# Clamps and reciprocals of the weight maxima: from VectorE to GpSimd

## The chip, the cores and the metric

The kernel runs on 8 cores of one Trainium2 chip, the same program on each. Core c takes 128 of the 1024 rows of x (four cores to each of two batches) and the whole context and all weights. Nothing passes between cores. The metric is the time on the device of the slowest core, in microseconds (us).

## The reference

```python
x = x + matmul(fake_quant(layernorm(x)), fake_quant(ctx))   # 8 bit, scale and zero point given
y = rmsnorm(layernorm(x)) * rmsnorm_weight
s = maximum(max(abs(y), axis=-1) / 127, 1e-8);   q  = clip(round(y / s), -127, 127)
ws = maximum(max(abs(W), axis=1) / 127, 1e-8);   Wq = clip(round(W / ws), -127, 127)   # for Wg, Wu, Wd
h = silu((q @ Wgq.T) * s * wsg.T) * ((q @ Wuq.T) * s * wsu.T)
q2, s2 quantized from h as q, s from y
out = x + (q2 @ Wdq.T) * s2 * wsd.T
```

D is 1024, the hidden width I is 2752, and the weights arrive in float32. Each row of a weight has a scale of its own, so each row needs its largest magnitude, a clamp from below, and a reciprocal, and is then multiplied and rounded to 8 bit on the chip.

## The kernel before

The work is cut by weight rows. The gate and up weights come as 22 tiles of 128 rows (the last has 64), gate and up side by side, 1 MB a tile, through 6 buffers. The down weights come as 8 tiles of 128 output rows by 2752, into the space that the transposed gate/up weights leave. All transfers are issued by SyncE in a fixed order; a gate/up load waits until GpSimd has rounded the tile 6 places before it (L234), and a down load until TensorE has projected with the chunk whose space it takes (L250).

There is no scheduler: the order on every engine is written out by hand, and semaphores join them. A gate/up tile passes these engines:

- VectorE, `weights(i)` (L485 to L492): the largest magnitude of gate and up per row (L489, a TENSOR_REDUCE to 128x2), then the reciprocal (L492). The clamp costs nothing here, as the tile is read with a padding column that holds the smallest allowed value.
- GpSimd, `round_w(i)` (L283): waits for `w_coef`, the reciprocal's semaphore, and rounds gate and up to int8 in two instructions (L288).
- TensorE transposes the int8 pairs as 16-bit words (L669) into one of 3 PSUM slots, ScalarE copies them out as bfloat16 (L335), and TensorE projects (L738) chunk by chunk. A chunk is 4 tiles, 512 columns; there are 6 chunks, 0 to 5, the last of 192 columns.

The scales of a chunk are applied to the projected values: for chunks 0 to 2 GpSimd multiplies the gate (L295), for the others VectorE does (L502); ScalarE computes the silu (L378), GpSimd multiplies it with the up scales (L301), and VectorE forms the hidden values (L510) and their maximum (L515). On GpSimd these multiplies stand between roundings, the one for chunk 0 behind the rounding of tile 8.

A down tile j passes VectorE, `d_max(j)` (L580, maximum to 128x1), `d_clamp(j)` (L585, a reduction over the maximum and a column that holds the smallest allowed value) and `d_invert(j)` (L589); then GpSimd, `round_d(j, g)` (L308) in two parts of 1536 and 1216 columns; then TensorE (L669), ScalarE (L335) and TensorE (L755). The silu multiplies of chunks 3, 4 and 5 stand on GpSimd behind the roundings (0, 0), (0, 1) and (1, 0). When the hidden values are all there, VectorE computes their scale (L593 to L595) and rounds the first part of them (L598). The last down tile, `LAST` = 7, comes in four transfers, and VectorE rounds its first part itself (L645). `finish` (L607, L610) scales and adds the result, and three stores follow.

Of the kernel before, what the change touches and what calls it, by code (L numbers as in the profile page):

```python
# [24 lines left out]
P = 128  # L25
# [8 lines left out]
def build_program(D, SK, I):  # L34
# [30 lines left out]
    def rows(i):  # L65
        return P if i < IT - 1 else I_LAST
# [12 lines left out]
    with ExitStack() as ctx:  # L79
# [184 lines left out]
        @block.gpsimd  # L264
        def _(pool):
            pool.memset(ident16[:, :], 0.0).then_inc(ident_made, 1)
            pool.memset(ident32[:, :], 0.0).then_inc(ident_made, 1)
            pool.memset(ones16[:, :], 1.0).then_inc(ident_made, 1)
            pool.wait_ge(ident_made, 3)
            for m in (ident32, ident16):  # L270
                pool.affine_select(out=m[:, :], in_=m[:, :], compare_op=ALU.not_equal, fill=1.0, base=0,
                                   pattern=[[-1, P]], channel_multiplier=1).then_inc(ident_made, 1)
            for slots in (w_slots, early_slots):
                for col in (PAD - 1, PAD + 2 * D):
                    pool.memset(slots[:, :, col:col + 1], SCALE_MIN * Q_MAX7).then_inc(pads_set, 1)
            pool.memset(d_part[:, :, :], SCALE_MIN * Q_MAX7).then_inc(parts_set, 1)

            def finish_ctx(k):
                pool.wait_ge(c_rounded, k + 1)
                pool.tensor_scalar(ctx_q[:, k, :], ctx_int[:, k % CI, :], -CENTRE, 1.0, ALU.add, ALU.mult)\  # L280
                    .then_inc(c_made, 1)

            def round_w(i):  # L283
                pool.wait_ge(w_coef, i + 1)
                if i >= WQ:
                    pool.wait_ge(tp_filled, turn_no["w", i - WQ] + 1)
                for n in range(2):
                    pool.tensor_scalar(w_int[0:rows(i), i % WQ, n * D:(n + 1) * D], w_floats(i)[:, n * D:(n + 1) * D],  # L288
                                       w_inv[0:rows(i), i, n:n + 1], Q_MAX7, ALU.mult, ALU.mult).then_inc(w_rounded, 1)

            def gate(c):
                cols = chunk_cols(c)
                pool.wait_ge(gate_copied, c + 1)
                pool.wait_ge(row_read, row_no["w", c, 0] + 1)
                pool.tensor_tensor(g_buf[:, c % 2, 0:cols], g_buf[:, c % 2, 0:cols], w_rows[:, c % 2, 0, 0:cols], ALU.mult)\  # L295
                    .then_inc(gate_lin, 1)

            def weigh_silu(c):
                cols = chunk_cols(c)
                pool.wait_ge(gate_act, c + 1)  # L300
                pool.tensor_tensor(g_buf[:, c % 2, 0:cols], g_buf[:, c % 2, 0:cols], w_rows[:, c % 2, 1, 0:cols], ALU.mult)\  # L301
                    .then_inc(silu_made, 1)

            def round_d(j, g):
                pool.wait_ge(d_coef, j + 1)
                if j > 1:
                    pool.wait_ge(tp_filled, turn_no["d", j - 2, g] + 1)
                pool.tensor_scalar(d_int[:, j % 2, part_cols(g)], d_stage[j][:, part_cols(g)], d_inv[:, j:j + 1], Q_MAX7,  # L308
                                   ALU.mult, ALU.mult).then_inc(d_rounded if j < LAST else d_last_rounded[g], 1)

            for b in range(KS // 2):
                finish_ctx(2 * b)
                finish_ctx(2 * b + 1)
                round_w(b)
            for i in range(KS // 2, IT):
                round_w(i)
                if i >= 2 * PER and i % PER == 0 and i // PER - 2 < POOL_GATES:
                    gate(i // PER - 2)
                if i >= 2 * PER and i % PER == 2:
                    weigh_silu(i // PER - 2)  # L320
            silu_after = {(0, 0): NCH - 3, (0, 1): NCH - 2, (1, 0): NCH - 1}
            for j in range(LAST):
                for g in range(len(parts)):
                    round_d(j, g)
                    if (j, g) in silu_after:
                        weigh_silu(silu_after[j, g])
            round_d(LAST, 1)


        @block.scalar  # L330
        def _(act):
# [100 lines left out]
            for j in range(Q2_AFTER + 1):  # L432
                for g in range(len(parts)):
                    empty_d(j, g)
                    if (j, g) == (0, 1):
                        silu(NCH - 1)

            act.wait_ge(h_coef, 1)
# [20 lines left out]
        def _(dve):  # L459
# [24 lines left out]
            def weights(i):  # L484
                if i == 0:  # L485
# [2 lines left out]
                with_pads = w_slot[i % WS][0:rows(i), PAD - 1:PAD - 1 + 2 * (D + 1)].rearrange("p (n d) -> p n d", n=2)  # L488
                nc.vector.tensor_reduce(w_amax[0:rows(i), i, :], with_pads, AX_X, ALU.max,  # L489
                                        apply_absolute_value=True).then_inc(w_maxed, 1)  # L490
                dve.wait_ge(w_maxed, i + 1)
                nc.vector.reciprocal(w_inv[0:rows(i), i, :], w_amax[0:rows(i), i, :]).then_inc(w_coef, 1)  # L492

            def gate(c):
                cols = chunk_cols(c)
# [87 lines left out]
            def d_clamp(j):
                dve.wait_ge(d_maxed, j + 1)
                nc.vector.tensor_reduce(d_amax[:, j:j + 1], d_part[:, j, 0:2], AX_X, ALU.max).then_inc(d_clamped, 1)  # L585

            def d_invert(j):
                dve.wait_ge(d_clamped, j + 1)
                nc.vector.reciprocal(d_inv[:, j:j + 1], d_amax[:, j:j + 1]).then_inc(d_coef, 1)  # L589
# [21 lines left out]


            d_max(0)
            d_clamp(0)
            d_invert(0)
            d_max(1)
            gate(NCH - 2)
            d_clamp(1)
            hidden(NCH - 3)
            d_invert(1)  # L620
            hidden_max(NCH - 3)
            gate(NCH - 1)
            d_max(2)
            d_clamp(2)
            hidden(NCH - 2)
            d_invert(2)
            hidden_max(NCH - 2)
            hidden(NCH - 1)
            hidden_max(NCH - 1)
            hidden_scale()  # L630
            for j in range(3, LAST):
                d_max(j)
                d_clamp(j)
                d_invert(j)
            for n in range(4):
                dve.wait_ge(d_last_in[n], 16)
                nc.vector.tensor_reduce(d_part[:, LAST, n:n + 1], d_stage[LAST][:, n * I // 4:(n + 1) * I // 4], AX_X, ALU.max,
                                        apply_absolute_value=True).then_inc(d_maxed, 1)
            dve.wait_ge(d_maxed, LAST + 4)
            nc.vector.tensor_reduce(d_amax[:, LAST:KD], d_part[:, LAST, :], AX_X, ALU.max).then_inc(d_clamped, 1)  # L640
            d_invert(LAST)

            dve.wait_ge(d_coef, KD)
            dve.wait_ge(tp_filled, turn_no["d", LAST - 2, 0] + 1)
            nc.vector.tensor_scalar(d_int[:, LAST % 2, part_cols(0)], d_stage[LAST][:, part_cols(0)], d_inv[:, LAST:KD],  # L645
                                    Q_MAX7, ALU.mult, ALU.mult).then_inc(d_last_rounded[0], 1)
# [11 lines left out]
        def _(pe):  # L658
# [97 lines left out]
                                                start=(k == 0), stop=(k == 2 * IB - 1))  # L756
                last.then_inc(down_mm, 1)

            pe.wait_ge(ident_made, 5)
            pe.wait_ge(prm_in, 16)  # L760
            for k in range(KD):
                last = nc.tensor.transpose(gu_flat[:, k * P:(k + 1) * P], prm[:, 4 + k:5 + k].to_broadcast([P, P]),
# [75 lines left out]
```

## Time and profile before

| | us |
|---|---|
| median of 3 runs | 145.91 (145.1 to 146.9) |
| the profiled execution | 146.24 |
| its spans on the 8 cores | 140.2 to 143.7 |
| the longest span | 143.7 (core 6) |
| the core of the page | 143.5 (core 1) |

A span runs from the first to the last instruction of a core. In the rows below PE is TensorE, PEld its weight loads, DVE VectorE, ACT ScalarE, POOL GpSimd and SP SyncE; L12 is line 12 of the kernel. A row of a timeline gives the start, the length, the engine and line, the operation with its tiles and shapes, and in brackets the idle time of the engine before it and what ended it.

### The profile page before, as it was taken

How to read it: one execution, taken by the hardware profiler on the slowest of the kernel's cores; microseconds unless marked ns; L12 is line 12 of the kernel's file. 1: busy time of each engine (PE TensorE's matmuls, PEld its weight loads, DVE VectorE, ACT ScalarE, POOL GpSimd, SP SyncE). 2: the span in 40 equal slices, each digit the busy share in tenths (PEclk: the TensorE clock that was granted, in tenths of full speed). 3: DMA queues.
4: the chain of work that ended last, by engine and by line, in shares of the span. 5: the costliest groups of instructions: out<-in, count | busy, mean ns of one | idle time of the engine just before them, and what ended most of it. 6: DMA issues, size and time to landing. Idle time of an engine off the chain costs nothing.

```text
span 143.5 us, 2250 instructions; the slowest of 8 cores (140.2 to 143.7 us)
## 1 busy us (share of the span) xinstructions
PE 79.8 (56%) x655; PEld 51.9 (36%) x655; DVE 106.8 (74%) x130; ACT 96.4 (67%) x87; POOL 90.9 (63%) x90
## 2 busy tenths in 40 slices
PE   1301476574840169945675576559833057888571
PEld 1200222222320046523342342335433047787571
DVE  1058343342698999999998797599999799999592
ACT  4204958476859625899788788769427259799850
POOL 3000478394960189569999999975594866888500
PEclk9999997768685555999999999999965555999998
DMA  4799999999999999999999999999999999700012
GB/s 20 191 303 340 338 297 340 322 363 333 338 343 340 345 322 251 308 322 297 299 327 317 327 322 260 259 408 308 322 319 312 347 335 318 270 8 5 2 73 75
DMA packets 5995, 39.20 MB, mean 273 GB/s; under 512 B 800, under 2 KB 1056, under 8 KB 1824
## 3 DMA queue, kind: packets, MB, share of 16 engines
q1 hardware_dynamic: 5984, 39.07, 85.0%
q8 instruction: 5, 0.08, 0.2%
q14 instruction: 6, 0.05, 0.1%
HBM read 38.54 MB, written 0.52 MB: 272 GB/s over the span
## 4 chain that ended last, share of the span: by engine, by line
DMA 27%; PE 17%; DVE 17%; issue 12%; POOL 11%; ACT 9%; SPq 4%; DVEq 1%; POOLq 0%; ACTq 0%
DMA w_words<-ctx 19%; POOL w_int L288 9%; DMA w_slots<-w_gate_up 8%; ACT wdT L335 6%; PE tp L669 5%; DVE w_amax L489 5%; PE y_acc L755 4%; PE gu L738 3%; DVE d_part L580 2%; SPq L235 2%; DVE x_t L546 1%; DVE h L510 1%; DVE wdT L651 1%; DVE w_slots L598 1%; PE row_ps L697 1%
## 5 line engine op out<-in xcount | busy, mean ns | idle before, releaser
L489 DVE TENSOR_REDUCE w_amax<-w_slots 128x2 f32<-128x2050 f32 (+1 forms) x16 | 36.6, 2288 | 13.7 <-DMA w_slots<-w_gate_up 13.4
L335 ACT ACTIVATE w_words<-tp 128x2048 bf16<-128x2048 int8 (+1 forms) x22 | 40.4, 1835 | 8.8 <-PE tp L669 8.5
L288 POOL TENSOR_SCALAR w_int<-w_slots,w_inv 128x1024 int8<-128x1024 f32 (+1 forms) x32 | 35.4, 1119 | 2.0 <-DVE w_inv L492 1.6
L308 POOL TENSOR_SCALAR w_slots<-w_words,d_inv 128x1216 int8<-128x1216 f32 (+1 forms) x15 | 22.3, 1500 | 8.8 <-DVE d_inv L589 5.6
L669 PE MATMUL tp<-ident,w_int 128*128 128x128 f16 (+1 forms) x176 | 17.7, 235 | 17.7 <-POOL w_int L288 17.6
L669 PEld LDWEIGHTS tp<-ident,w_int 128*128 128x128 f16 (+1 forms) x176 | 12.4, 106 | 29.0 <-issue 28.4
L580 DVE TENSOR_REDUCE d_part<-w_words 128x1 f32<-128x2752 f32 x7 | 21.1, 3014 | 0.0
L335 ACT ACTIVATE wdT<-tp 128x1536 bf16<-128x1536 int8 (+2 forms) x15 | 18.6, 1349 | 3.1 <-PE tp L669 3.1
L280 POOL TENSOR_SCALAR wdT<-wdT 128x1024 bf16<-128x1024 uint8 x8 | 8.3, 1043 | 19.5 <-ACT wdT L349 19.2
L288 POOL TENSOR_SCALAR w_int<-wdT,w_inv 128x1024 int8<-128x1024 f32 x12 | 13.3, 1120 | 8.0 <-DVE w_inv L492 8.0
L489 DVE TENSOR_REDUCE w_amax<-wdT 128x2 f32<-128x2050 f32 x6 | 13.7, 2289 | 3.9 <-DMA wdT<-w_gate_up 3.9
L349 ACT ACTIVATE wdT<-w_words,prm,cst 128x1024 uint8<-128x1024 f32 x8 | 9.6, 1233 | 7.3 <-DMA w_words<-ctx 7.3
L669 PE MATMUL tp<-ident,w_slots 128*128 128x128 f16 (+1 forms) x99 | 9.1, 250 | 8.3 <-DVE w_slots L598 7.0
L738 PE MATMUL gu<-w_words,qT 128*128 128x512 bf16 x48 | 13.0, 408 | 0.0
L362 ACT ACTIVATE w_rows<-row_ps 128x512 f32<-128x512 f32 (+3 forms) x15 | 8.1, 540 | 6.4 <-PE row_ps L697 4.0
L738 PE MATMUL y_acc<-w_words,qT 128*128 128x512 bf16 (+1 forms) x48 | 10.5, 354 | 2.9 <-DVE h L510 2.9
L755 PE MATMUL y_acc<-wdT,q2T 128*128 128x128 bf16 (+1 forms) x154 | 10.9, 232 | 1.6 <-ACT wdT L335 1.1
L717 PE MATMUL gu<-wdT,ones 128*128 128x512 bf16 x16 | 7.2, 543 | 7.1 <-POOL wdT L280 7.0
L669 PEld LDWEIGHTS tp<-ident,w_slots 128*128 128x128 f16 (+1 forms) x99 | 7.8, 117 | 9.0 <-issue 8.9
L755 PEld LDWEIGHTS y_acc<-wdT,q2T 128*128 128x128 bf16 (+1 forms) x154 | 9.8, 104 | 2.2 <-issue 2.2
L669 PE MATMUL tp<-ident,wdT 128*128 128x128 f16 x8 | 1.2, 299 | 14.8 <-ACT wdT L388 8.7
L697 PE MATMUL row_ps<-ident,w_amax 128*128 128x128 f32 (+1 forms) x44 | 8.1, 304 | 1.2 <-ACT w_rows L362 1.0
(98 smaller groups left out, 109.6 us busy)
## 6 DMA issues: line engine op xcount, KB each, us to landing
w_slots<-w_gate_up SPq DMA_DIRECT2D x15, 1024.0 KB, 12.2
w_words<-w_down SPq DMA_DIRECT2D x7, 1376.0 KB, 18.7
wdT<-w_gate_up SPq DMA_DIRECT2D x6, 1024.0 KB, 10.7
w_words<-ctx SPq DMA_DIRECT2D x4, 1024.0 KB, 19.0
w_words<-w_down SPq DMA_DIRECT2D x4, 344.0 KB, 16.9
x_t<-x SPq DMA_DIRECT2D x1, 512.0 KB, 6.4
w_slots<-w_gate_up SPq DMA_DIRECT2D x1, 512.0 KB, 11.0
out<-yw SPq DMA_DIRECT2D x1, 256.0 KB, 2.0
```

The costliest lines, as they stand in the source:

```text
L280: pool.tensor_scalar(ctx_q[:, k, :], ctx_int[:, k % CI, :], -CENTRE, 1.0, ALU.add, ALU.mult)\
L288: pool.tensor_scalar(w_int[0:rows(i), i % WQ, n * D:(n + 1) * D], w_floats(i)[:, n * D:(n + 1) * D], w_inv[0:rows(i), i, n:n + 1], Q_MAX7, ...
L308: pool.tensor_scalar(d_int[:, j % 2, part_cols(g)], d_stage[j][:, part_cols(g)], d_inv[:, j:j + 1], Q_MAX7, ALU.mult, ALU.mult).then_inc(d ...
L335: nc.scalar.activation(dst, turned(n, blocks, width, dt), ACT.Copy, bias=bias).then_inc(tp_emptied, 1)
L349: nc.scalar.activation(ctx_int[:, k % CI, :], ctx_pair[k // 2][:, k % 2 * D:(k % 2 + 1) * D], ACT.Identity, bias=prm[:, 3:4], scale=cst[:, ...
L362: nc.scalar.activation(dst, row_ps[:, 0:dst.shape[1]], ACT.Copy, scale=1.0 / Q_MAX7).then_inc(row_read, 1)
L489: nc.vector.tensor_reduce(w_amax[0:rows(i), i, :], with_pads, AX_X, ALU.max, apply_absolute_value=True).then_inc(w_maxed, 1)
L580: nc.vector.tensor_reduce(d_part[:, j, 0:1], d_stage[j], AX_X, ALU.max, apply_absolute_value=True).then_inc(d_maxed, 1)
L669: last = nc.tensor.transpose(tp[0:cols, n % TPS, b * P:b * P + part], words[:, at:at + cols], ident16[0:part, 0:part])
L697: last = nc.tensor.transpose(row_ps[:, b * P:b * P + part], column.to_broadcast([part, P]), ident32[0:part, 0:part])
L738: ins = nc.tensor.matmul(gate_up[c][:, n, 0:cols], qT[:, k, :], wT[c][:, n, k, :], start=(k == 0), stop=(k == KD - 1))
L755: last = nc.tensor.matmul(y, q2T[0:pair_rows(k), k, :], wdT[0:pair_rows(k), k, j * P:(j + 1) * P], start=(k == 0), stop=(k == 2 * IB - 1))
```

## The change

GpSimd gets a constant tile `less_one` of -1.0. In front of each rounding of a gate/up tile it computes `w_inv` itself, as the maxima to the power of -1, and waits for the result. For the down tiles 0 to 6 it clamps the maximum with a `tensor_scalar` and takes the power, both ahead of the first part's rounding and each followed by a wait. VectorE's reciprocals L492 go, and so do its clamps and reciprocals of the down tiles 0 to 6. The last down tile stays with VectorE, with a semaphore of its own (`d_last_coef`), and VectorE waits there for GpSimd's last clamp.

```diff
+        less_one = sb("less_one", [P, 2], F32)
...
+        d_last_coef = sem("d_last_coef")
...
+            pool.memset(less_one[:, :], -1.0).then_inc(ident_made, 1)
+            pool.wait_ge(ident_made, 4)
...
             def round_w(i):
+                pool.wait_ge(w_maxed, i + 1)
+                pool.tensor_tensor(w_inv[0:rows(i), i, :], w_amax[0:rows(i), i, :], less_one[0:rows(i), :], ALU.pow)\
+                    .then_inc(w_coef, 1)
                 pool.wait_ge(w_coef, i + 1)
...
             def round_d(j, g):
-                pool.wait_ge(d_coef, j + 1)
+                if j < LAST and g == 0:
+                    pool.wait_ge(d_maxed, j + 1)
+                    pool.tensor_scalar(d_amax[:, j:j + 1], d_part[:, j, 0:1], SCALE_MIN * Q_MAX7, None, ALU.max)\
+                        .then_inc(d_clamped, 1)
+                    pool.wait_ge(d_clamped, j + 1)
+                    pool.tensor_tensor(d_inv[:, j:j + 1], d_amax[:, j:j + 1], less_one[:, 0:1], ALU.pow).then_inc(d_coef, 1)
+                pool.wait_ge(*((d_coef, j + 1) if j < LAST else (d_last_coef, 1)))
...
             def weights(i):
...
-                dve.wait_ge(w_maxed, i + 1)
-                nc.vector.reciprocal(w_inv[0:rows(i), i, :], w_amax[0:rows(i), i, :]).then_inc(w_coef, 1)
...
-            d_clamp(0)
-            d_invert(0)
...
             for j in range(3, LAST):
                 d_max(j)
-                d_clamp(j)
-                d_invert(j)
...
             dve.wait_ge(d_maxed, LAST + 4)
+            dve.wait_ge(d_clamped, LAST)
             nc.vector.tensor_reduce(d_amax[:, LAST:KD], d_part[:, LAST, :], AX_X, ALU.max).then_inc(d_clamped, 1)
-            d_invert(LAST)
+            dve.wait_ge(d_clamped, KD)
+            nc.vector.reciprocal(d_inv[:, LAST:KD], d_amax[:, LAST:KD]).then_inc(d_last_coef, 1)
```

GpSimd, from the tiles 19 and 20 to the first part of down tile 1, before (`w_int` is the rounded gate/up tile, `w_slots` its source or, with `w_words` as the source, the rounded down tile; `g_buf` holds a chunk's gate or silu values):

```order
L288 TENSOR_SCALAR w_int<-w_slots,w_inv 128x1024 x4
L288 TENSOR_SCALAR w_int<-w_slots,w_inv 64x1024 x2
L308 TENSOR_SCALAR w_slots<-w_words,d_inv 128x1536
L301 TENSOR_TENSOR g_buf<-g_buf,w_rows 128x512
L308 TENSOR_SCALAR w_slots<-w_words,d_inv 128x1216
L301 TENSOR_TENSOR g_buf<-g_buf,w_rows 128x512
L308 TENSOR_SCALAR w_slots<-w_words,d_inv 128x1536
```

GpSimd at the same place after the change, from tile 20 on (`less_one` marks a power, `d_amax<-d_part` a clamp):

```order
L288 TENSOR_TENSOR w_inv<-w_amax,less_one 128x2
L294 TENSOR_SCALAR w_int<-w_slots,w_inv 128x1024 x2
L288 TENSOR_TENSOR w_inv<-w_amax,less_one 64x2
L294 TENSOR_SCALAR w_int<-w_slots,w_inv 64x1024 x2
L313 TENSOR_SCALAR d_amax<-d_part 128x1
L316 TENSOR_TENSOR d_inv<-d_amax,less_one 128x1
L320 TENSOR_SCALAR w_slots<-w_words,d_inv 128x1536
L307 TENSOR_TENSOR g_buf<-g_buf,w_rows 128x512
L320 TENSOR_SCALAR w_slots<-w_words,d_inv 128x1216
L307 TENSOR_TENSOR g_buf<-g_buf,w_rows 128x512
L313 TENSOR_SCALAR d_amax<-d_part 128x1
L316 TENSOR_TENSOR d_inv<-d_amax,less_one 128x1
```

Each pair of roundings now has a power ahead of it, and the first silu multiply (L301 before, L307 after) stands behind a clamp and a power more.

VectorE, from the rounding of the hidden values over the down tiles 3 and 4, before (`d_part` is the maximum, `d_amax` the clamped one, `d_inv` the reciprocal):

```order
L598 TENSOR_SCALAR w_slots<-h,m 128x1536
L580 TENSOR_REDUCE d_part<-w_words 128x1
L585 TENSOR_REDUCE d_amax<-d_part 128x1
L589 RECIPROCAL d_inv<-d_amax 128x1
L580 TENSOR_REDUCE d_part<-w_words 128x1
```

VectorE at the same place after the change, up to the rounding of the last down tile:

```order
L600 TENSOR_SCALAR w_slots<-h,m 128x1536
L590 TENSOR_REDUCE d_part<-w_words 128x1 x4
L631 TENSOR_REDUCE d_part<-w_words 128x1 x4
L635 TENSOR_REDUCE d_amax<-d_part 128x1
L637 RECIPROCAL d_inv<-d_amax 128x1
L641 TENSOR_SCALAR w_slots<-w_words,d_inv 128x1536
```

The four maxima of the down tiles 3 to 6 now follow each other directly, and only the last tile keeps its clamp and reciprocal on VectorE.

## Rows read from the trace of the kernel before

**Rows 1.** The page's head and busy time of each engine (share of the span).

```profile
span 143.5 us, 2250 instructions; the slowest of 8 cores (140.2 to 143.7 us)
...
PE 79.8 (56%) x655; PEld 51.9 (36%) x655; DVE 106.8 (74%) x130; ACT 96.4 (67%) x87; POOL 90.9 (63%) x90
```

**Rows 2.** Spans of the cores.

```profile
core 1: 143.5 us, clock 0.855
...
core 6: 143.7 us, clock 0.843
```

**Rows 3.** Core 1, busy time (and instructions) by stretch, DMA share last but one.

```profile
62.10:98.80 36.70, 23.27 (x178) 12.88 (x176) 31.52 (x30) 31.20 (x26) 35.92 (x32) 1.00 1.00 313
...
114.10:135.60 21.50, 15.62 (x213) 14.37 (x213) 19.27 (x20) 19.19 (x16) 16.02 (x11) 0.81 0.49 168
```

**Rows 4.** Core 1, timeline of GpSimd: start, length, what, idle time before.

```profile
49.73 2.21 POOL L288 TENSOR_SCALAR w_int<-wdT,w_inv 128x1024 int8<-128x1024 f32 x2 [7.99 <-DVE w_inv L492]
...
62.13 1.27 POOL L295 TENSOR_TENSOR g_buf<-g_buf,w_rows 128x512 f32<-128x512 f32 x1 [2.71 <-DVE w_inv L492]
...
96.60 2.20 POOL L288 TENSOR_SCALAR w_int<-w_slots,w_inv 64x1024 int8<-64x1024 f32 x2 [0.26 <-DVE w_inv L492]
102.15 1.54 POOL L308 TENSOR_SCALAR w_slots<-w_words,d_inv 128x1536 int8<-128x1536 f32 x1 [3.34 <-DVE d_inv L589]
```

**Rows 5.** Core 1, timeline of VectorE around tile 5 and the first w_down tiles.

```profile
46.94 2.29 DVE L489 TENSOR_REDUCE w_amax<-wdT 128x2 f32<-128x2050 f32 x1
49.33 0.17 DVE L492 RECIPROCAL w_inv<-w_amax 128x2 f32<-128x2 f32 x1
...
98.44 3.01 DVE L580 TENSOR_REDUCE d_part<-w_words 128x1 f32<-128x2752 f32 x1
...
101.92 3.02 DVE L580 TENSOR_REDUCE d_part<-w_words 128x1 f32<-128x2752 f32 x1
...
105.51 0.74 DVE L510 SCALAR_TENSOR_TENSOR h<-y_acc,s_act,g_buf 128x512 f32<-128x512 f32 x1
```

**Rows 6.** Core 1, timeline of GpSimd at the start: a wait for itself.

```profile
1.34 0.20 POOL L268 MEMSET ones<- 128x128 bf16 x1
1.75 0.54 POOL L271 TENSOR_SCALAR_AFFINE_SELECT ident<-ident 128x128 f32<-128x128 f32 x2 [0.20 <-POOL ones L268]
```

**Rows 7.** Core 1, GpSimd's groups by form: busy us, mean ns.

```profile
L301 POOL TENSOR_TENSOR g_buf<-g_buf,w_rows 128x512 f32<-128x512 f32 x5 | 6.3, 1270 | 0.3 <-ACT g_buf L378 0.3
...
L301 POOL TENSOR_TENSOR g_buf<-g_buf,w_rows 128x192 f32<-128x192 f32 x1 | 0.6, 588 | 2.4 <-ACT g_buf L378 2.4
```

**Rows 8.** Core 1, VectorE's groups by form.

```profile
L492 DVE RECIPROCAL w_inv<-w_amax 128x2 f32<-128x2 f32 x21 | 3.5, 166 | 2.6 <-DVE w_amax L489 0.5
...
L502 DVE TENSOR_TENSOR g_buf<-y_acc,w_rows 128x512 f32<-128x512 f32 x1 | 0.7, 681 | 0.0
```

**Rows 9.** Core 1, timeline of GpSimd in the last stage.

```profile
119.50 2.80 POOL L308 TENSOR_SCALAR w_slots<-w_words,d_inv 128x1536 int8<-128x1536 f32 x2 [2.54 <-PE tp L669]
...
129.95 2.80 POOL L308 TENSOR_SCALAR w_slots<-w_words,d_inv 128x1536 int8<-128x1536 f32 x2 [0.69 <-DVE d_inv L589]
```

**Rows 10.** Core 1, timeline of VectorE in the last stage.

```profile
115.74 3.00 DVE L580 TENSOR_REDUCE d_part<-w_words 128x1 f32<-128x2752 f32 x1
...
119.20 3.02 DVE L580 TENSOR_REDUCE d_part<-w_words 128x1 f32<-128x2752 f32 x1
```

**Rows 11.** Core 1, timeline of ScalarE in the last stage.

```profile
122.77 12.47 ACT L335 ACTIVATE wdT<-tp 128x1536 bf16<-128x1536 int8 x10 [0.86 <-PE tp L669]
```

**Rows 12.** The page's DMA issues: KB each, median us to landing.

```profile
w_slots<-w_gate_up SPq DMA_DIRECT2D x15, 1024.0 KB, 12.2
```

**Rows 13.** Core 1, timeline of GpSimd while the context is loaded.

```profile
21.75 2.17 POOL L280 TENSOR_SCALAR wdT<-wdT 128x1024 bf16<-128x1024 uint8 x2 [1.00 <-ACT wdT L349]
...
28.53 2.17 POOL L280 TENSOR_SCALAR wdT<-wdT 128x1024 bf16<-128x1024 uint8 x2 [2.29 <-ACT wdT L349]
...
35.07 1.04 POOL L280 TENSOR_SCALAR wdT<-wdT 128x1024 bf16<-128x1024 uint8 x1 [2.05 <-ACT wdT L349]
```

More of the change, by code:

```diff
@@ L268, in _ @@
             pool.memset(ones16[:, :], 1.0).then_inc(ident_made, 1)
-            pool.wait_ge(ident_made, 3)
+            pool.memset(less_one[:, :], -1.0).then_inc(ident_made, 1)
+            pool.wait_ge(ident_made, 4)
             for m in (ident32, ident16):
@@ L434, in _ @@
                     empty_d(j, g)
-                    if (j, g) == (0, 1):
+                    if (j, g) == (0,1):
                         silu(NCH - 1)
@@ L581, in d_max @@
                                         apply_absolute_value=True).then_inc(d_maxed, 1)
[L583 to L589, printed above, removed]
             def hidden_scale():
@@ L613, in _ @@
             d_max(0)
-            d_clamp(0)
-            d_invert(0)
             d_max(1)
             gate(NCH - 2)
-            d_clamp(1)
             hidden(NCH - 3)
-            d_invert(1)
             hidden_max(NCH - 3)
@@ L623, in _ @@
             d_max(2)
-            d_clamp(2)
             hidden(NCH - 2)
-            d_invert(2)
             hidden_max(NCH - 2)
@@ L639, in _ @@
             dve.wait_ge(d_maxed, LAST + 4)
+            dve.wait_ge(d_clamped, LAST)
             nc.vector.tensor_reduce(d_amax[:, LAST:KD], d_part[:, LAST, :], AX_X, ALU.max).then_inc(d_clamped, 1)
-            d_invert(LAST)
-            dve.wait_ge(d_coef, KD)
+            dve.wait_ge(d_clamped, KD)
+            nc.vector.reciprocal(d_inv[:, LAST:KD], d_amax[:, LAST:KD]).then_inc(d_last_coef, 1)
+            dve.wait_ge(d_last_coef, 1)
             dve.wait_ge(tp_filled, turn_no["d", LAST - 2, 0] + 1)
@@ L757, in down @@
                 last.then_inc(down_mm, 1)
-            pe.wait_ge(ident_made, 5)
+            pe.wait_ge(ident_made, 6)
             pe.wait_ge(prm_in, 16)
```

## The prediction

> **What bounds the kernel now.** I read the page's head first. No engine is full: VectorE works 74% of the span, ScalarE 67%, GpSimd 63% [rows 1]. The page is of core 1, 143.5 us; the longest span is core 6's, 143.7 [rows 2]. I work on core 1, whose GpSimd has least to spare of the long cores, and come back to core 6 at the end. An average over the span says little, so next I read the busy time by stretch. From 62.1 to 98.8 us GpSimd works 35.92 of 36.70 us while VectorE works 31.52 and ScalarE 31.20 [rows 3]: here GpSimd is the bound, rounding the gate/up tiles 9 to 21. The DMA share is 1.00 in the same stretch, so the DMA engines never run dry, but they are several tiles ahead: a load of 1 MB lands 12.2 us after its issue [rows 12], and at 313 GB/s [rows 3] one takes 3.35 us, so about 8.9 us of lateness at the issue can pass before a tile comes later.
>
> The timeline of GpSimd then shows where the stretch begins and what room stands behind it. It begins with the multiply of chunk 0 at 62.13; the last rounding starts at 96.60 and lasts 2.20; the first w_down tile follows at 102.15, after 3.34 us of waiting for VectorE's reciprocal [rows 4]. This wait is the only large reserve. Last I read the final stage, 114.1 to 135.6: VectorE is busy 19.27 and ScalarE 19.19 of 21.50 us, GpSimd 16.02 [rows 3]. VectorE's maxima run at a period of 3.46 us there [rows 10], GpSimd's roundings at (129.95 - 119.50)/3 = 3.48 [rows 9], and ScalarE does ten copies in 12.47 us without a gap [rows 11]. The output waits for these copies.
>
> **What the change removes.** 22 reciprocals of 166 ns [rows 8] go from VectorE, and seven clamps and seven reciprocals of the w_down tiles. In the stretch that GpSimd bounds this hides behind GpSimd and is worth nothing. At the first w_down tile VectorE saves 101.92 - (98.44 + 3.01) = 0.47 us [rows 5]; in the last stage about 3.46 - 3.00 = 0.46 for each of four tiles [rows 10], beside ScalarE's copies, which do not get shorter. I count it at nothing, with a rival for the case that it counts.
>
> **What it adds.** In front of each rounding GpSimd does a power of 128x2 values and then waits for its own result, because the rounding reads it. Call the power p and the cost of one tile U = p + wait. The wait is read where GpSimd waits for itself at the start: the memset ends at 1.54, the select starts at 1.75, 0.20 us idle [rows 6]. VectorE's wait for itself is shorter, 49.33 - (46.94 + 2.29) = 0.10 [rows 5]; that is the lower end. I take 0.20, GpSimd's own row.
>
> The power is not in the trace. From below: GpSimd's multiply takes 1270 ns for 512 columns and 588 for 192 [rows 7], so 2.13 ns a column and 588 - 192 x 2.13 = 179 ns at no columns. A power of two columns should not be under p = 0.18. From above: as dear as the 512-column multiply, p = 1.27. Two rows stand between. VectorE does the multiply of 512 columns in 681 ns [rows 8], so GpSimd takes 1.87 times as long; its reciprocal times that is 0.31. But a power is no single operation, and I give its arithmetic as much as the fixed part: p = 0.36, my choice, much nearer the lower end since the tile has two columns. So U = 0.56.
>
> **The sum on core 1, in terms of p.** (1) Tile 5: before, the maximum ends at 46.94 + 2.29 = 49.23 and GpSimd starts at 49.73 [rows 4, 5], with a step of 0.23 from the reciprocal's end (49.50). After, the power starts at 49.46 and the rounding at 49.46 + U, that is U - 0.27 later. The chunk-0 multiply at 62.13 waits for the chain of TensorE and ScalarE behind that tile; I take it as late by the same.
> (2) From there GpSimd has 35.92 us of work [rows 3] and 13 powers, and is done at 62.13 + U - 0.27 + 35.92 + 13U = 97.78 + 14U = 105.6. The first w_down maximum is ready at 101.45 [rows 5]; with the step, the 3.34 us of waiting are used up from U = 0.28 on.
> (3) Then come the clamp (0.18, the fixed part), its wait (0.20), the power p and its wait (0.20). The first w_down rounding starts at 97.78 + 14(p + 0.20) + 0.58 + p = 101.16 + 15p, before at 102.15.
> (4) Behind it come the 1.54 us rounding and the 1.27 us multiply of chunk 3, and VectorE's L510 waits for that multiply. Before, the multiply was done by about 104.92 and L510 began at 105.51 [rows 4, 5, 7]: 0.5 us to spare after a step of 0.1. L510 is then late by 101.16 + 15p - 102.15 - 0.5 = 15p - 1.49, and all up to the scale of the hidden layer with it: TensorE's last projection, the transposes, ScalarE's copies and silu. Inside this piece GpSimd's second clamp and power lie in the idle time ahead of its last silu multiply.
> (5) Last stage: the maximum of tile 3 ends at 118.74 [rows 10]; with 0.23 + 0.18 + 0.20 + p + 0.20 the rounding starts at 119.55 + p, before at 119.50. From then on GpSimd's period is 2.80 + 0.58 + p = 3.38 + p. Tile 6 starts at 119.55 + p + 3(3.38 + p) = 129.69 + 4p against 129.95 [rows 9]. ScalarE's last of ten copies begins near 122.77 + 12.47 - 1.25 = 134.0 and the rounding before it ended at 132.75; about 0.6 of that goes to the transposes (my estimate), so 0.6 is spare. Late by 4p - 0.26 - 0.6 = 4p - 0.86.
>
> Together 19p - 2.35; at p = 0.36 it is 4.5 us. Core 1 goes from 143.5 to 148.0, the longest span from 143.7 to 148.0, which is 4.3 more. The profiled execution took 146.24 us, 2.5 more than its longest span, so it becomes 150.5; the median shown, 145.91, lies 0.33 below it: 150.2. Core 6 waited 2.6 us more for its last loads and so has more room; core 1 or one like it ends last.
>
> The DMA engines do not run dry: the last gate/up loads are issued on GpSimd's roundings, by then late by up to 7 x 0.56 + 0.29 = 4.2 us, under the 8.9 above. The w_down loads stand behind them on SyncE's queue and come later by as much, into a queue that is still full.
>
> **The rivals.** *The power is cheap.* With p = 0.18 the sum is 1.1 us, 0.9 over the longest span: 146.8, no change that can be told. With the short wait of 0.10 it is 1.8 less, 145.0. For it: two columns only. Against it: the arithmetic would have to be free. It decides below p = 0.28.
> *The power is dear.* At p = 0.8 the sum gives 12.9 us, 158.6; at p = 1.27 it gives 21.8, 167.5. The DMA would then follow GpSimd too. For it: GpSimd computes a power by program. Against it: nothing this small in the trace costs so much.
> *The first power is slow.* GpSimd's first call of a power, at tile 0, could stall while its code is fetched; the rows show no such start for the operations that they hold. GpSimd idles 1.00, 2.29 and 2.05 us between the context steps behind that tile [rows 13], 5.3 in all, and three powers with their waits take 3 x 0.56 = 1.7 of it. So a stall decides from 3.6 us on; one of twice that leaves the attention 3.6 us late: 153.8. The Trainium skill says (GPSIMD Engine Reference, section 2.1 on instruction dispatch) that a first call into newly loaded GpSimd code waits some 6 us for the load; by that figure the time would be 152.6, an estimate, and no run here shows whether it holds for a power.
> *VectorE's relief counts.* If U stays under 0.28, GpSimd is not late at the first w_down tile, VectorE's 0.47 there and 4 x 0.46 in the last stage all reach the end and a further 0.4 with the clamps between: 2.7 us less, 143.2. For it: VectorE has the highest share [rows 1] and its maxima follow without a gap. Against it: 14 waits alone cost 2.8 us at 0.20, and ScalarE's copies have no gap either [rows 11].
>
> **How the numbers follow.** About 2%, 2.9 us, is what a measurement of this kernel can tell from no change. Forecast, p from 0.28 to 0.8: 0.46. Cheap power: 0.33. Dear: 0.12. Slow first call: 0.04. Relief: 0.05, half of it beyond 2%. Faster is thus 0.02, the same 0.33 + 0.03 = 0.36, slower 0.46 + 0.12 + 0.04 = 0.62. The range runs from the cheap power with a short wait, 145.3, to p = 0.8, 159; it leaves out the dear power's far part and the relief. The likeliest value alone is uncertain by 19 us for each us of p.
>
> **What would show each step.** The power's row in GpSimd's groups gives p, and the gap behind it the wait: 0.36 and 0.20 if I am right. GpSimd should stand without other idle time from about 62 us to the first w_down rounding, which should start near 106.6 on core 1, with the 3.34 us wait gone. VectorE should wait for GpSimd at L510. The roundings of the last stage should come at a period of 3.74 us. I am wrong if GpSimd still waits for VectorE before the first w_down tile, if p is outside 0.18 to 0.8, or if the loads come late and VectorE waits for DMA longer than before.

## The result, and the profile after

The kernel became slower: 157.6 us median (156.75 to 158.49, 4 runs) against 146.12 (145.1 to 146.9, 4 runs) on the same chip, a ratio of 1.0791 with the interval [1.07, 1.0882]. That is 11.5 us more, where the prediction said 4.3. The direction and the range (145.3 to 159.0) held, the size did not. The profiled execution took 158.49 us, the highest of the four.

The page's head and busy times, to be read beside [rows 1]: GpSimd went from 90.9 us with 90 instructions to 112.2 with 127, VectorE from 106.8 with 130 to 100.4 with 94.

```profile
span 157.0 us, 2252 instructions; the slowest of 8 cores (153.0 to 157.0 us)
...
PE 86.4 (55%) x655; PEld 53.1 (34%) x655; DVE 100.4 (64%) x94; ACT 96.5 (61%) x87; POOL 112.2 (71%) x127
```

The spans of the two cores that are read below; core 1 is the one on which the prediction works, 143.5 us before [rows 2].

```profile
core 1: 153.6 us, clock 0.856
...
core 7: 157.0 us, clock 0.837
```

The price of the new instructions, from GpSimd's groups by form on core 1 (count, busy us, mean ns, idle time ahead of them):

```profile
L288 POOL TENSOR_TENSOR w_inv<-w_amax,less_one 128x2 f32<-128x2 f32 x21 | 14.7, 701 | 3.8 <-DVE w_amax L501 3.8
...
L316 POOL TENSOR_TENSOR d_inv<-d_amax,less_one 128x1 f32<-128x1 f32 x7 | 4.7, 674 | 1.0
...
L313 POOL TENSOR_SCALAR d_amax<-d_part 128x1 f32<-128x1 f32 x7 | 1.5, 220 | 0.6
```

A power of two columns takes 0.70 us. The prediction took 0.36. The reciprocal that it replaces took 0.166 on VectorE [rows 8].

GpSimd's timeline on core 1 shows where this goes (start, length, what, idle time ahead):

```profile
18.49 0.71 POOL L288 TENSOR_TENSOR w_inv<-w_amax,less_one 128x2 f32<-128x2 f32 x1
...
24.00 0.71 POOL L288 TENSOR_TENSOR w_inv<-w_amax,less_one 128x2 f32<-128x2 f32 x1
...
49.01 0.70 POOL L288 TENSOR_TENSOR w_inv<-w_amax,less_one 128x2 f32<-128x2 f32 x1 [3.85 <-DVE w_amax L501]
49.95 2.21 POOL L294 TENSOR_SCALAR w_int<-wdT,w_inv 128x1024 int8<-128x1024 f32 x2 [0.23 <-PE tp L665]
...
62.06 1.27 POOL L301 TENSOR_TENSOR g_buf<-g_buf,w_rows 128x512 f32<-128x512 f32 x1 [0.58 <-DVE w_amax L501]
63.29 0.70 POOL L288 TENSOR_TENSOR w_inv<-w_amax,less_one 128x2 f32<-128x2 f32 x1
64.22 2.21 POOL L294 TENSOR_SCALAR w_int<-w_slots,w_inv 128x1024 int8<-128x1024 f32 x2 [0.23 <-POOL w_inv L288]
66.39 0.70 POOL L288 TENSOR_TENSOR w_inv<-w_amax,less_one 128x2 f32<-128x2 f32 x1
...
107.62 2.21 POOL L294 TENSOR_SCALAR w_int<-w_slots,w_inv 64x1024 int8<-64x1024 f32 x2 [0.23 <-POOL w_inv L288]
109.91 0.22 POOL L313 TENSOR_SCALAR d_amax<-d_part 128x1 f32<-128x1 f32 x1
110.28 0.58 POOL L316 TENSOR_TENSOR d_inv<-d_amax,less_one 128x1 f32<-128x1 f32 x1
111.34 1.55 POOL L320 TENSOR_SCALAR w_slots<-w_words,d_inv 128x1536 int8<-128x1536 f32 x1 [0.48 <-POOL d_inv L316]
...
127.42 2.80 POOL L320 TENSOR_SCALAR w_slots<-w_words,d_inv 128x1536 int8<-128x1536 f32 x2 [0.23 <-POOL d_inv L316]
...
139.57 4.70 POOL L320 TENSOR_SCALAR w_slots<-w_words,d_inv 128x1536 int8<-128x1536 f32 x3 [0.23 <-POOL d_inv L316]
```

Three readings. The power and its wait cost 0.70 + 0.23 = 0.93 us a tile (64.22 to 63.29). The wait of 3.34 us ahead of the first w_down tile [rows 4] is gone: the clamp follows the last gate/up rounding at once, and the w_down rounding starts at 111.34 instead of 102.15. And the starts at 127.42 and 139.57, with two between them, give the last stage a period of 12.15/3 = 4.05 us, before 3.48 [rows 9].

VectorE on core 1 hands the lateness on:

```profile
114.22 0.75 DVE L520 SCALAR_TENSOR_TENSOR h<-y_acc,s_act,g_buf 128x512 f32<-128x512 f32 x1 [3.56 <-POOL g_buf L307]
...
121.81 0.16 DVE L597 RECIPROCAL m<-s 128x1 f32<-128x1 f32 x1
...
138.73 0.16 DVE L635 TENSOR_REDUCE d_amax<-d_part 128x1 f32<-128x5 f32 x1 [0.82 <-POOL d_amax L313]
...
145.67 0.75 DVE L609 SCALAR_TENSOR_TENSOR yw<-y_acc,s,w_rows 128x512 f32<-128x512 f32 x1 [5.32 <-ACT w_rows L374]
```

L520 is the L510 of before, where it started at 105.51 without a wait [rows 5]; now it waits 3.56 us for GpSimd and is 8.71 late. ScalarE's ten copies, which ran without a gap before [rows 11], are now broken by a wait for the transposes:

```profile
130.31 10.07 ACT L347 ACTIVATE wdT<-tp 128x1536 bf16<-128x1536 int8 x8 [1.12 <-PE tp L665]
142.50 2.58 ACT L347 ACTIVATE wdT<-tp 128x1536 bf16<-128x1536 int8 x2 [2.12 <-PE tp L665]
```

They end at 145.08. Before the change they ended at 122.77 + 12.47 = 135.24 [rows 11], so they are now 9.84 late. Of this lateness 8.71 is there at L520 and the rest, 1.13, comes behind it.

### The profile page after: what moved, and what is told of

Read it like the earlier page. It is cut to its first block, busy times and chain, and to the rows that moved or that the text cites. A ratio compares the mean times of both kernels' runs of the same rounds, so it can differ in the third digit from the quotient of the medians.

```text
span 157.0 us, 2252 instructions; the slowest of 8 cores (153.0 to 157.0 us)
## 1 busy us (share of the span) xinstructions
PE 86.4 (55%) x655; PEld 53.1 (34%) x655; DVE 100.4 (64%) x94; ACT 96.5 (61%) x87; POOL 112.2 (71%) x127
## 4 chain that ended last, share of the span: by engine, by line
DMA 26%; POOL 22%; issue 20%; PE 12%; DVE 11%; SPq 3%; POOLq 3%; ACT 1%; DVEq 0%; ACTq 0%
DMA w_words<-ctx 18%; POOL w_int L294 9%; DMA w_words<-w_down 8%; POOL w_inv L288 5%; DVE w_amax L501 4%; PE gu L734 3%; POOL g_buf L301 2%; POOL g_buf L307 2%; PE row_ps L693 2%; POOLq L79 2%; DVE d_part L590 2%; POOL w_slots L320 2%; SPq L237 2%; PE y_acc L751 1%; PE tp L665 1%
## 5 line engine op out<-in xcount | busy, mean ns | idle before, releaser
L501 DVE TENSOR_REDUCE w_amax<-w_slots 128x2 f32<-128x2050 f32 (+1 forms) x16 | 36.1, 2283 | 16.2 <-DMA w_slots<-w_gate_up 15.9
L665 PE MATMUL tp<-ident,w_int 128*128 128x128 f16 (+1 forms) x176 | 19.2, 243 | 30.8 <-POOL w_int L294 30.7
L320 POOL TENSOR_SCALAR w_slots<-w_words,d_inv 128x1216 int8<-128x1216 f32 (+1 forms) x15 | 21.6, 1446 | 1.8 <-POOL d_inv L316 1.8
L590 DVE TENSOR_REDUCE d_part<-w_words 128x1 f32<-128x2752 f32 x7 | 20.7, 3009 | 0.0
L288 POOL TENSOR_TENSOR w_inv<-w_amax,less_one 128x2 f32<-128x2 f32 (+1 forms) x22 | 15.4, 700 | 5.9 <-DVE w_amax L501 5.9
L501 DVE TENSOR_REDUCE w_amax<-wdT 128x2 f32<-128x2050 f32 x6 | 13.6, 2283 | 5.5 <-DMA wdT<-w_gate_up 5.5
L294 POOL TENSOR_SCALAR w_int<-wdT,w_inv 128x1024 int8<-128x1024 f32 x12 | 14.2, 1198 | 1.4 <-POOL w_inv L288 1.2
L734 PE MATMUL gu<-w_words,qT 128*128 128x512 bf16 x48 | 14.5, 444 | 0.0
L751 PE MATMUL y_acc<-wdT,q2T 128*128 128x128 bf16 (+1 forms) x154 | 11.7, 242 | 1.6 <-ACT wdT L347 1.1
L751 PEld LDWEIGHTS y_acc<-wdT,q2T 128*128 128x128 bf16 (+1 forms) x154 | 10.6, 110 | 2.0 <-issue 2.0
L734 PE MATMUL y_acc<-w_words,qT 128*128 128x512 bf16 (+1 forms) x48 | 11.2, 367 | 0.0
```

The costliest lines, as they stand in the source:

```text
L288: pool.tensor_tensor(w_inv[0:rows(i), i, :], w_amax[0:rows(i), i, :], less_one[0:rows(i), :], ALU.pow)\
L665: last = nc.tensor.transpose(tp[0:cols, n % TPS, b * P:b * P + part], words[:, at:at + cols], ident16[0:part, 0:part])
L734: ins = nc.tensor.matmul(gate_up[c][:, n, 0:cols], qT[:, k, :], wT[c][:, n, k, :], start=(k == 0), stop=(k == KD - 1))
L751: last = nc.tensor.matmul(y, q2T[0:pair_rows(k), k, :], wdT[0:pair_rows(k), k, j * P:(j + 1) * P], start=(k == 0), stop=(k == 2 * IB - 1))
```

## The experiments

Theory A: the power instruction itself is dear. Theory B: each added instruction and its wait on GpSimd is dear, whatever it computes. The predicted rivals on VectorE's relief and on a slow first power were tried too. Edits are shown against the changed kernel, and for the kernel without clamps and reciprocals, the trials of widths and the last experiment against the kernel before. Ratios are against the kernel before on the same chip; its median was 146.33 us in the first four experiments and 144.21, on another chip, in the last four, so only ratios are compared across the two.

**A multiply in place of the power.**

```diff
-pool.tensor_tensor(w_inv[0:rows(i), i, :], w_amax[0:rows(i), i, :], less_one[0:rows(i), :], ALU.pow)\
+pool.tensor_tensor(w_inv[0:rows(i), i, :], w_amax[0:rows(i), i, :], less_one[0:rows(i), :], ALU.mult)\
...
-    pool.tensor_tensor(d_inv[:, j:j + 1], d_amax[:, j:j + 1], less_one[:, 0:1], ALU.pow).then_inc(d_coef, 1)
+    pool.tensor_tensor(d_inv[:, j:j + 1], d_amax[:, j:j + 1], less_one[:, 0:1], ALU.mult).then_inc(d_coef, 1)
```

> The changed kernel with each of GpSimd's powers replaced by a multiply of the same shape on the same tiles (the reciprocals are left out, the values are not those of the reference). Same instructions, same waits. Theory A, the power's own 0.70 us is the mis-sized term: the multiply takes 0.18 to 0.2 us, the pitch from one to the next rounding falls by 0.5, and the sum 19p - 2.35 gives about 1.3 us over the kernel before: 146.5 to 148. Theory B, what costs is one more instruction with a wait for itself in GpSimd's queue, whatever it computes: 155 to 158, as with the power.

Measured: 147.5 us, ratio 1.0101 [1.0017, 1.0186]. GpSimd's groups by form on core 7:

```profile
L288 POOL TENSOR_TENSOR w_inv<-w_amax,less_one 128x2 f32<-128x2 f32 x21 | 4.1, 194 | 5.9 <-DVE w_amax L501 5.9
```

The multiply of the same shape takes 0.194 us, and 1.0791 - 1.0101 = 0.069, or 10.1 us, is gone; 19 x (0.70 - 0.194) = 9.6 was to go by the prediction's own sum. Theory A holds and B falls, as the multiply leaves every instruction and wait in its place: all the added instructions and waits together, with a cheap operation, cost 1%.

**Only the w_down tiles on GpSimd.** VectorE takes the gate/up reciprocals again.

```diff
 def round_w(i):
-    pool.wait_ge(w_maxed, i + 1)
-    pool.tensor_tensor(w_inv[0:rows(i), i, :], w_amax[0:rows(i), i, :], less_one[0:rows(i), :], ALU.pow)\
-        .then_inc(w_coef, 1)
...
+    dve.wait_ge(w_maxed, i + 1)
+    nc.vector.reciprocal(w_inv[0:rows(i), i, :], w_amax[0:rows(i), i, :]).then_inc(w_coef, 1)
```

> Only the down tiles' clamps and powers on GpSimd; the gate/up reciprocals back on VectorE. By the sum with p = 0.57 (as measured for 128x1): 0.2 us at the first down tile, 4 x 0.57 - 0.86 = 1.4 us in the last stage, together 1.5 to 2.2 us: 147.5 to 148.5. If the last stage were the main cause of the 11.5 us it would be 152 or more; if VectorE's relief counted there, under 145.

Measured: 147.39 us, ratio 1.0074 [1.0024, 1.0124], some 1.1 us, a little under the 1.5 to 2.2 us that were expected.

**Only the gate/up tiles on GpSimd.** The w_down clamps and reciprocals stay on VectorE as before.

```diff
 def round_d(j, g):
-    if j < LAST and g == 0:
-        pool.wait_ge(d_maxed, j + 1)
...
-        pool.tensor_tensor(d_inv[:, j:j + 1], d_amax[:, j:j + 1], less_one[:, 0:1], ALU.pow).then_inc(d_coef, 1)
-    pool.wait_ge(*((d_coef, j + 1) if j < LAST else (d_last_coef, 1)))
+    pool.wait_ge(d_coef, j + 1)
```

> Only the gate/up powers on GpSimd; the down tiles' clamps and reciprocals back on VectorE. By the sum with U = 0.93: 97.78 + 14 x 0.93 - 102.15 - 0.5 = 8.1 us at VectorE's hidden values and nothing in the last stage: 153.5 to 155. If GpSimd's lateness in the gate/up stage were taken up by its 3.3 us of waiting and by the queue of loads, it would be under 150.

Measured: 155.54 us, ratio 1.0646 [1.0555, 1.0737], the most of the loss. This is 9.4 us, more than expected; on core 1 the span grew by 7.9 (151.4 against 143.5), close to the 8.1 of the sum, and the longest span, 153.7, is that of core 4. GpSimd on core 1:

```profile
109.98 1.54 POOL L313 TENSOR_SCALAR w_slots<-w_words,d_inv 128x1536 int8<-128x1536 f32 x1
...
127.10 2.80 POOL L313 TENSOR_SCALAR w_slots<-w_words,d_inv 128x1536 int8<-128x1536 f32 x2 [2.91 <-DVE d_inv L592]
130.59 2.80 POOL L313 TENSOR_SCALAR w_slots<-w_words,d_inv 128x1536 int8<-128x1536 f32 x2 [0.69 <-PE tp L672]
```

The first w_down rounding follows the last gate/up rounding with no wait, since VectorE's reciprocal was ready long before; and the last stage has its old period of 3.49. So the gate/up powers make the lateness up to there, and the w_down powers the longer period. The two halves add up to 7.2%; together they cost 7.9%, a difference inside the intervals.

**No clamps and reciprocals on either engine.** They are left out for all tiles but the last w_down tile, and GpSimd rounds with a constant as soon as the maximum is there. This bounds what VectorE's relief can be worth.

```diff
-pool.wait_ge(w_coef, i + 1)
+pool.wait_ge(w_maxed, i + 1)
...
-                   w_inv[0:rows(i), i, n:n + 1], Q_MAX7, ALU.mult, ALU.mult).then_inc(w_rounded, 1)
+                   less_one[0:rows(i), n:n + 1], Q_MAX7, ALU.mult, ALU.mult).then_inc(w_rounded, 1)
...
-                dve.wait_ge(w_maxed, i + 1)
-                nc.vector.reciprocal(w_inv[0:rows(i), i, :], w_amax[0:rows(i), i, :]).then_inc(w_coef, 1)
```

> Clamps and reciprocals of all tiles but the last down tile left out on both engines; GpSimd rounds with a constant (values are not those of the reference) as soon as VectorE's maximum is there. This is what VectorE's relief is worth alone. Theory A: VectorE is hidden behind GpSimd and, in the last stage, behind ScalarE, so 145 to 146.3, within noise of before. The rival of the prediction in which the relief counts: 143.2 or less.

Measured: 145.89 us, ratio 0.9982 [0.9937, 1.0027]. With the reciprocals at no cost on any engine the kernel gains nothing that can be told. The relief rival falls, and with it any hope for a cheaper way to move them.

**Powers of different widths**, put at the start of the kernel before, one behind the other:

```diff
+for op, n in ((ALU.mult, 2), (ALU.pow, 1), (ALU.pow, 2), (ALU.pow, 4), (ALU.pow, 8), (ALU.pow, 32), (ALU.pow, 2)):
+    pool.wait_ge(tried, tries)
+    pool.tensor_tensor(trial_out[:, 0:n], trial[:, 0, 0:n], trial[:, 1, 0:n], op).then_inc(tried, 1)
```

> The kernel before, with a row of trials on GpSimd in its idle time at the start, each waiting for the one before: a multiply of 128x2, then powers of 128x1, 128x2, 128x4, 128x8, 128x32 and once more 128x2 (3.0 to the power of -1). Theory A1, the power costs by the column, as the 0.70 us for two columns and 0.57 for one suggest: 0.13 us a column over some 0.45, so 0.96 for 4, 1.5 for 8, 4.6 for 32. Theory A2, the power is one fixed call whatever the width: 0.6 to 0.9 us for all. The second power of two columns as long as the first if no code has to be loaded.

GpSimd's groups by form on core 3 (the three of 128x2 are the multiply and two powers; 144.4 us in all, one run):

```profile
L286 POOL TENSOR_TENSOR h<-h 128x32 f32<-128x32 f32 x1 | 5.4, 5426 | 0.1
...
L286 POOL TENSOR_TENSOR h<-h 128x8 f32<-128x8 f32 x1 | 1.6, 1636 | 0.1
L286 POOL TENSOR_TENSOR h<-h 128x2 f32<-128x2 f32 x3 | 1.6, 532 | 0.4
L286 POOL TENSOR_TENSOR h<-h 128x4 f32<-128x4 f32 x1 | 1.0, 1007 | 0.1
...
L286 POOL TENSOR_TENSOR h<-h 128x1 f32<-128x1 f32 x1 | 0.6, 563 | 0.1
```

With 0.194 for the multiply, the powers of two columns take (3 x 532 - 194)/2 = 701 ns, as in the changed kernel. From 8 to 32 columns a column costs (5426 - 1636)/24 = 158 ns, from 1 to 4 it is (1007 - 563)/3 = 148. So a power costs some 0.40 us, and 0.15 to 0.16 more for each column, where 0.13 was expected; a column of the multiply costs 2.13 ns [rows 7].

**The power one tile ahead.** For tiles 10 to 21 it is issued ahead of the rounding of the tile before, so that the wait for the own result falls away.

```diff
 def round_w(i):
+    if i <= 9:
+        invert_w(i)
+    if 9 <= i < IT - 1:
+        invert_w(i + 1)
```

> The changed kernel with the powers of tiles 10 to 21 put one tile earlier, each in front of the rounding of the tile before, so that nothing waits for a power just issued. If the 0.23 us behind each power is the wait for its result, 12 such waits go: 2.5 to 2.9 us less than the changed kernel, 154.3 to 155.5. If the gap is GpSimd's own time to finish a power and start the next instruction, nothing changes: 157 to 158.

Measured: 152.83 us, ratio 1.0601 [1.0552, 1.065], 1.9% or 2.8 us less than the change as it is. The intervals of the two ratios leave about 1.5 us on either side of this difference and of the next one, so the rows carry the argument. GpSimd's timeline on core 1:

```profile
64.90 2.21 POOL L300 TENSOR_SCALAR w_int<-w_slots,w_inv 128x1024 int8<-128x1024 f32 x2
67.07 0.70 POOL L288 TENSOR_TENSOR w_inv<-w_amax,less_one 128x2 f32<-128x2 f32 x1
67.76 2.21 POOL L300 TENSOR_SCALAR w_int<-wdT,w_inv 128x1024 int8<-128x1024 f32 x2
```

From power to rounding it is 0.69 us now, 0.93 before, and the bound stage gets shorter by 12 of these differences, 2.9 us. The wait is a real cost, but a quarter of the tile's; the power is the rest.

**One power for two tiles**, of 128x4 values, for tiles 9 to 20.

```diff
+def invert_w(i, n=1):
+    pool.wait_ge(w_maxed, i + n)
+    pool.tensor_tensor(w_inv[0:rows(i), i:i + n, :], w_amax[0:rows(i), i:i + n, :],
+                       less_one[0:rows(i), 0:2 * n].rearrange("p (n e) -> p n e", e=2), ALU.pow)\
+        .then_inc(w_coef, n)
...
 def round_w(i):
...
+    if i < 9 or i == IT - 1:
+        invert_w(i)
+    elif i % 2 == 1:
+        invert_w(i, 2)
```

> The changed kernel with one power of 128x4 for each two of the tiles 9 to 20 in place of two powers of 128x2: six powers and six waits fewer. Theory A1 (by the column, 0.13 us each): a pair costs 0.96 + 0.23 = 1.19 instead of 1.86, 6 x 0.67 = 4.0 us less: 153 to 154.2. Theory A2 (a fixed call): 6 x 0.93 = 5.6 us less, 151.5 to 152.5. If all of the 0.70 goes by the column, only 6 waits go, 1.4 us less: 155.8 to 156.6.

Measured: 152.42 us, ratio 1.0586 [1.0542, 1.0631], 2.05% or 3.0 us less than the change. GpSimd's timeline on core 1:

```profile
68.64 1.02 POOL L288 TENSOR_TENSOR w_inv<-w_amax,less_one 128x4 f32<-128x4 f32 x1
69.89 2.21 POOL L301 TENSOR_SCALAR w_int<-wdT,w_inv 128x1024 int8<-128x1024 f32 x2 [0.23 <-POOL w_inv L288]
```

A pair costs 1.25 us instead of 2 x 0.93 = 1.86, so six pairs save 3.7; 4.0 were expected and 3.0 arrived. A price by the column alone would have saved less than half of that, a fixed price more. It stays 5.9% slower than the kernel before.

**GpSimd beside VectorE, without any power.** In the changed kernel's profile the rounding of tile 4 takes 3.73 us on core 1, before 2.21. In a copy of the kernel before, that rounding was therefore held back until VectorE works on the attention's result.

```diff
 pool.wait_ge(w_coef, i + 1)
+if i == 4:
+    pool.wait_ge(x1_part, 1)
```

> The kernel before with GpSimd's rounding of tile 4 held until VectorE has made the first part of the attention sum, so that it runs beside VectorE's two additions and scalings that read two SBUF tiles (L546 and L552). In the changed kernel this rounding, pushed there by the powers, took 3.2 to 4.2 us instead of 2.21, and L552 1.5 to 1.6 instead of 1.28. If the two engines get in each other's way when VectorE reads two SBUF tiles, the same is seen here without any power: rounding 3 to 4.3 us, VectorE's pair longer by up to 0.9 us. If it comes from the power, 2.21 and 1.28 as before.

Measured: 143.55 us, one run. Core 1, timelines of VectorE (first two rows) and GpSimd:

```profile
39.62 1.23 DVE L548 SCALAR_TENSOR_TENSOR x_t<-x_t,h 128x1024 f32<-128x1024 f32 x1 [0.17 <-DVE x_t L544]
...
41.30 1.60 DVE L554 SCALAR_TENSOR_TENSOR yw<-x_t,less_mean,wdT 128x1024 f32<-128x1024 f32 x1 [0.18 <-DVE less_mean L551]
```

```profile
39.68 4.21 POOL L290 TENSOR_SCALAR w_int<-wdT,w_inv 128x1024 int8<-128x1024 f32 x2 [1.63 <-DVE x_t L544]
48.08 2.21 POOL L290 TENSOR_SCALAR w_int<-wdT,w_inv 128x1024 int8<-128x1024 f32 x2 [4.20 <-DVE w_inv L494]
```

The same rounding takes 4.21 us beside VectorE's steps and 2.21 alone, and L554 takes 1.60 where it takes 1.28 in the kernel before. Both VectorE steps read two tiles of 128x1024. The Trainium skill states (SBUF — State Buffer, section "Who interferes with whom") that a VectorE instruction with two SBUF inputs contends with a GpSimd instruction that reads SBUF. These rows agree: 4.21 against 2.21, and 1.60 against 1.28. It needs no power: the change only moves the rounding, and this one run shows no time lost at the end (143.55 against a median of 144.21).

The kernel before has the same collision with the loss on the other side. Its rows on core 1, GpSimd and VectorE:

```profile
39.53 2.21 POOL L288 TENSOR_SCALAR w_int<-wdT,w_inv 128x1024 int8<-128x1024 f32 x2
40.90 1.92 DVE L546 SCALAR_TENSOR_TENSOR x_t<-x_t,h 128x1024 f32<-128x1024 f32 x1 [0.17 <-DVE x_t L542]
```

There the rounding starts first and keeps its 2.21 us, while L546 takes 1.92. In the changed kernel L546, now L556, also starts at 40.90 on core 1 but ahead of the rounding (41.44), and takes 1.23.

## Why the prediction was right and wrong

**The step that failed is the price of the power**, p = 0.36, "nearer the lower end since the tile has two columns". It measured 0.70 in the changed kernel. The prediction scaled from plain operations: it counted the fixed part of GpSimd's multiply, 0.18, twice, with VectorE's reciprocal times 1.87 (0.31) as a row nearby, and took the two columns as next to nothing. The power has a column price of 0.15 to 0.16 us, some 70 times the multiply's 2.13 ns, beside a fixed part of 0.40, and two columns are 0.3 us of it. The rule of the Trainium skill (GPSIMD Engine Reference, section 8, Key points) that VectorE is about twice as fast for elementwise work would have led to the same place, an estimate of 0.33; measured it is 0.70 against 0.166, 4.2 times.

**The mechanism held in the main.** With 0.70 the prediction's 19p - 2.35 gives 10.95 us on core 1, and core 1's span grew by 10.1. That the measured time still lies in the range follows from the range's width: it went up to p = 0.8. Its lower end is 145.3, where the rival that it stands for comes to 145.0. The terms one by one, on core 1:

- (1) Tile 5 did not pass its lateness on. Its rounding started 0.22 later than before (49.95 against 49.73 [rows 4]), not U - 0.27 = 0.66. VectorE reached tile 5 0.36 earlier (its maximum starts at 46.58 instead of 46.94), because L556 is 0.69 shorter beside the later rounding of tile 4 and L562 0.32 longer, and the step from the maximum to the power was 0.14, not 0.23. The multiply of chunk 0 came at 62.06, before at 62.13. The prediction did not have this collision.
- (2) From there GpSimd is the bound as said: 35.92 us of work [rows 3] and 13 x 0.93 lead from 62.06 to 110.07, and the last rounding ended at 109.83. The windows of this stretch show it busy for 45.55 of 48.94 us; the gaps are almost only the waits of 0.23.

```profile
62.06:111.00 48.94, 29.30 (x194) 15.60 (x193) 33.99 (x20) 32.68 (x27) 45.55 (x47) 0.90 0.99 291
```

- (3) 101.16 + 15 x 0.70 = 111.66 for the first w_down rounding; it was 111.34. The wait behind the power is 0.48 there instead of 0.20, for a reason that no row shows.
- (4) L510 late by 15 x 0.70 - 1.49 = 9.0; it was 8.71. Of this 0.74 is given back up to the hidden layer's scale, 121.81 against 113.84 before, 7.97 late. Half of it, 0.37, is a clamp that VectorE no longer does there (from L590 to the next L520 it is 2.93 us, before 3.30), the rest in the main a wait for GpSimd's last silu multiply that is gone, 0.28 before. The prediction had nothing there.
- (5) The last stage: 4 x 0.70 - 0.86 = 1.94 more; it was 9.84 - 7.97 = 1.87. The power of one column is 0.57 there, so the predicted period of 3.38 + p is 3.95; it measured 4.05, with three waits and a clamp of 0.22 where 0.18 stood. That 1.94 and 1.87 agree is partly luck. With 0.57 the sum would give 1.42; in it tile 6 is 4 x 0.57 - 0.26 = 2.02 late, where it was 139.57 - 129.95 - 7.97 = 1.65, and the 0.6 us to spare that the prediction estimated ahead of ScalarE's last copies were not there: tile 6 starts 9.62 late and the copies end 9.84 late.

The wait behind a power, 0.20 by GpSimd's own row [rows 6], measured 0.23.

**The loads.** VectorE does wait longer for gate/up loads, which was named as a sign of error: 16.2 + 6.7 us ahead of L501 on core 1, before 13.7 + 3.9. But GpSimd has no gap from it in the bound stretch, and the DMA share stays at 0.99. The loads follow GpSimd and land sooner after their issue, on core 1 in 8.5 us instead of 12.2 [rows 12]; the page after is of core 7, where it is 8.8 instead of 13.2. That they find a shorter queue is the likely reason, which no run isolates:

```profile
w_slots<-w_gate_up SPq DMA_DIRECT2D x15, 1024.0 KB, 8.8
```

**The rivals.** The cheap power is refuted by the rows, though the multiply shows that its sum was sound (1.0101, where 1.1 us were forecast for p = 0.18). The dear power, from 0.8 on, did not come, but its reason came nearest: the power's own arithmetic is the cost. What stood against it, "nothing this small in the trace costs so much", was an argument from what the trace happened to hold. The slow first power: it took 0.71 us at 18.49, like all the others, so the Trainium skill's wait of some 6 us for a first call into newly loaded code (GPSIMD Engine Reference, section 2.1, Instruction dispatch) does not show for a power here. VectorE's relief, 2.7 us, is refuted by the kernel without reciprocals.

**The longest core** was not "core 1 or one like it" but core 7, 3.4 us behind core 1. The granted clock of TensorE makes most of that. First core 7 and then core 1 over the last context matmuls (busy us by engine, then the clock, the DMA share and GB/s):

```profile
36.50:40.50 4.00, 3.76 (x12) 1.49 (x12) 2.29 (x2) 2.73 (x3) 3.67 (x5) 0.50 1.00 338
```

```profile
36.20:39.10 2.90, 2.05 (x8) 0.64 (x8) 2.26 (x2) 2.62 (x3) 2.57 (x4) 1.00 1.00 319
```

Core 7 has 0.50 there, the level of 1.2 GHz, and core 1 has 1.00, that of 2.4; in the 6 us before, from 30 us on, both had been at 0.59 to 0.60, TensorE busy for 3.92 us on core 7 and 4.40 on core 1. VectorE's next step, at L552, starts at 40.50 on core 7, after 1.11 us of waiting for TensorE, and at 39.05 on core 1. VectorE then takes 0.34 longer at L556 (1.57 against 1.23), as GpSimd's rounding starts ahead of it on core 7 (41.74 against 42.36) and behind it on core 1. The same happens at chunk 3, just before the hidden layer's end; TensorE on core 7 and on core 1:

```profile
109.89 3.43 PE L734 MATMUL gu<-w_words,qT 128*128 128x512 bf16 x8
```

```profile
107.57 1.89 PE L734 MATMUL gu<-w_words,qT 128*128 128x512 bf16 x8
```

The clock is 0.50 on core 7 from 107 to 112 us, after 0.92 from 102 on with TensorE busy for 2.77 of 5 us; core 1 stays at 1.00. That is 1.54 us more for the same eight matmuls, and the silu multiply of chunk 3, which follows the first w_down rounding at once on core 1, waits for ScalarE on core 7. The three pieces make 3.3 of the 3.4 us. In the other three executions the longest spans are 156.1, 155.1 and 155.2 us, on cores 7, 2 and 4, so the longest core changes from one execution to the next; whether the change makes the low level likelier is open.

## What to carry to other kernels

Before an operation is moved to another engine, ask for its price there by itself: one trial at the idle start of the kernel, in two or three widths, would have given the 0.70 us on which all else hung. Where a price must be chosen without a row, a power is not priced from the plain operations beside it, however few the columns: here 0.15 us a column against 2.13 ns. And look whether the engine that is relieved sets any end: here its work was worth nothing that could be told even when it vanished, while the engine that received it had 35.92 of 36.70 us taken.

## What the runs showed of the hardware

- GpSimd's power to -1 takes some 0.40 us plus 0.15 to 0.16 us for a column of 128 partitions (0.56 at one, 5.43 at 32), its multiply 0.19 us at one and at two columns.
- GpSimd's rounding of 128x2048 values takes 4.21 us instead of 2.21 while VectorE runs instructions that read two tiles, and such an instruction takes 1.60 instead of 1.28. Where the rounding started 1.37 us ahead, it kept its 2.21 and VectorE's L546 took 1.92 instead of 1.23. The power of one column takes 1.29 instead of 0.57 on core 1 where VectorE rounds the hidden values beside it; that this is the same contention was not tried.
- Transfers whose issue waits for a slower engine landed sooner, 8.5 us instead of 12.2 on core 1, with the DMA engines as full as before.
